# One semaphore wait per step operation, loops that begin at slot 11, the transposed state in the down bank, and moved VectorE slots, in a recurrent transformer block

## The chip, the core and the metric

The kernel runs on one core of one Trainium2 chip. Its time is the device time of one execution, in microseconds. Five engines run their own instruction streams and meet only at semaphores: TensorE (PE; its weight loads are shown apart as PEld), VectorE (DVE), ScalarE (ACT), GpSimd (POOL) and SyncE (SP, which here issues DMAs).

## What is computed

The input is 4 sequences of 1024 positions with 128 features. The reference, cut to what matters:

```
x = x + 0.5 * ffn(layernorm(x))            # ternary up/down, gelu, rms norms: "pre"
x = x + rnn(layernorm(x))                  # h = tanh(xi + h @ Wh.T + bh), 1024 steps
x = x + 0.5 * ffn(layernorm(x))            # "post"
x = x + 0.5 * L1_ffn(layernorm(x))         # attention output is scattered, then a layer norm
x = x + L1_attn(layernorm(x))              # windows of 8 differences, weighted by guides
x = x + 0.5 * L1_ffn(layernorm(x))
```

Only the second line goes from step to step: step t needs h of step t-1 for its 4 sequences. All else works on whole positions.

## The kernel before, in words

The 4096 rows (time by sequence) are cut into 32 tiles of 128 rows. A tile is 32 time steps of 4 sequences. Every engine walks through tiles r and steps ("slots") k = 0 to 31. In each slot it does the step of the recurrence, and then a hand-written piece of the work on other tiles: `fill(r, par, k)` lists, engine by engine, what stands at slot k. Four groups of pieces are in flight at once: "pre" (the first feed-forward of tile r+1), "first" (the second feed-forward of the tile whose recurrence has just ended), "traj" (the window stage of the tile before that) and "last" (the final norm, one tile later still).

The step is computed in high precision from parts. In order, for step k:

- PE adds `wh_low · h_near(k-1)` to bank ZP (`ahead_step`), and ACT takes its tanh as the 16-bit `guess(k)` (`foresee`).
- PE adds three products of `guess(k-1)` to bank Z, and then `wh_low · h_lo(k-1)` (`low_step`), which completes Z.
- ACT takes tanh of Z twice, as `HF` in fp32 and as `h_near` in 16 bits (`step`).
- DVE subtracts: `h_lo(k) = HF(k) - guess(k)` (`step` on DVE).

Two rings of dependences close over this: h_near to ZP to guess and Z to HF to h_near, and HF to h_lo to Z to HF. The order on an engine is the order in which the program is written, so a piece of `fill` that is late holds the next step on that engine.

DVE's step has these two waits ahead of one subtraction, and PE's `ahead_step` has the like for guess and near:

```
dve.wait_ge(guess_ready, r * STEPS + (k + 1))
dve.wait_ge(h_ready, r * STEPS + (k + 1))
nc.vector.tensor_tensor(h_lo[par][:, cols], HF[:, cols], guess[par][:, cols], ALU.subtract)
```

Tiles 0 to 3 and the last ones are written out; the ones between run in a hardware loop with two tiles in its body (`Fori`), in every engine. In the loop, semaphore values come from a register, so each engine also runs a register operation per step. Before the change every engine's loop begins at slot 0 of tile 4 and ends behind slot 31 of tile 29: 13 passes, 12 branches back.

PSUM bank TA holds two things: T (transposes, 128 columns) and A (window products, 129 columns). Bank DN holds the down product and the squares of the feed-forwards.

Of the kernel before, what the change touches and what calls it, by code (L numbers as in the profile page):

```python
# [22 lines left out]
P = 128  # L23
# [18 lines left out]
FIRST_LOOP, END_LOOP = 4, 30  # L42


def build(nc, x, wup_t, wdown_t, wi_t, wh_t, b_i, b_h, guides, ln_g, ln_b, ident32, ident16, diag_mask,
          window_mats, window_eps, out):
    ctx = ExitStack()
    with ctx:  # L48
# [228 lines left out]
        def _(pool):  # L277
# [40 lines left out]
            def fill(r, par, k, only=None):  # L318
# [40 lines left out]
                if k == 21 and pre:  # L359
                    root(ln_r[:], ln_mv[:, 2:3], p_mhalf[:], "lnve", "lnr", n_pre)  # L360
# [26 lines left out]
        def _(act):  # L387
# [33 lines left out]
            def fill(r, par, k, only=None):  # L421
                pre, first, traj, last = stages(r, only)
                n_pre, n_a, n_b, n_c = r + 2, r, r - 1, r - 2
                if k == 6 and pre:
                    high(F["pre"]["a_hi"][:], T, "prexsT", "prea_hi", n_pre)
                if k == 8 and first:
                    high(F["post"]["a_hi"][:], T, "postxsT", "posta_hi", n_a)
                if k == 9 and pre:
                    gelu_high("pre", n_pre, 0)
                if k == 10 and pre:  # L430
                    gelu_full("pre", n_pre, 0)
                if k == 11 and pre:
# [20 lines left out]
                if k == 20 and traj:  # L453
# [10 lines left out]
            def iteration(r, par, rnn=True):  # L464
                for k in range(STEPS):
                    if rnn:
                        step(r, par, k)
                    fill(r, par, k)
                    if rnn and k + 1 < STEPS:
                        foresee(r, par, k + 1)  # L470
                    elif not (isinstance(r, int) and r + 1 == TILES) and k + 1 == STEPS:
                        foresee(r + 1, 1 - par, 0)
# [3 lines left out]
            iteration(-1, 1, rnn=False)  # L476
            for r in range(FIRST_LOOP):
                iteration(r, r % 2)
# [3 lines left out]
            for r in range(END_LOOP, TILES):  # L482
                iteration(r, r % 2)
# [5 lines left out]
        def _(dve):  # L489
            def step(r, par, k):  # L490

                cols = slice(BATCH * k, BATCH * k + BATCH)
                dve.wait_ge(guess_ready, r * STEPS + (k + 1))
# [69 lines left out]
            def fill(r, par, k, only=None):  # L563
# [9 lines left out]
                if k == 1:  # L573
                    if pre:
                        aggr(fp["mv"][:, 0:2], fp["bn"][:], "prebn", "premv", n_pre)
                    if first:
                        after(dve, "hT", n_a)
                        nc.vector.tensor_tensor(x2[pa][:], T, x1[pa][:], ALU.add).then_inc(S["x2"], 1)
                    if pre:
                        add_eps(fp["mv"], "premv", "preve", n_pre)  # L580
# [10 lines left out]
                if k == 3:  # L591
                    if last:
# [3 lines left out]
                                                ALU.max).then_inc(S["wden"], 1)  # L596
                    if first:
                        add_eps(fa["mv"], "postmv", "postve", n_a)
                    if pre:
                        ffn_den("pre", n_pre)  # L600
# [71 lines left out]
                if k == 18:  # L672
                    if traj:
                        low(u_lo[:], T, u_hi[:], "uhi", "ulo", n_b)
                    if pre:
                        out_den("pre", n_pre)
                if k == 19 and pre:
                    out_scale("pre", n_pre)
                    ffn_out("pre", n_pre, x1[1 - par][:], tile_of(r + 1))
                if k == 20 and pre:  # L680
                    after(dve, "prey", n_pre)
                    stats(ln_bn[:], x1[1 - par][:], "lnbn")
                    aggr(ln_mv[:, 0:2], ln_bn[:], "lnbn", "lnmv", n_pre)
                if k == 21:
                    if pre:
                        add_eps(ln_mv, "lnmv", "lnve", n_pre)
                    if traj:
                        after(dve, "th", n_b)
                        nc.vector.tensor_scalar(omt[:], th[:], -1.0, 1.0, ALU.mult, ALU.add).then_inc(S["omt"], 1)
                if k in (22, 24) and traj:  # L690
# [56 lines left out]
            def iteration(r, par, rnn=True):  # L747
                for k in range(STEPS):
                    if rnn:
                        step(r, par, k)  # L750
                    if isinstance(r, int) and r == -1:
                        first_tile(k)
                    if isinstance(r, int) and r == 0:
                        prepare_guides(k)
                    fill(r, par, k)
# [111 lines left out]
            iteration(-1, 1, rnn=False)  # L867
            for r in range(FIRST_LOOP):
                iteration(r, r % 2)
            with dve.Fori(FIRST_LOOP, END_LOOP, 2) as r:  # L870
                iteration(r, 0)
                iteration(r + 1, 1)
            for r in range(END_LOOP, TILES):
                iteration(r, r % 2)
# [5 lines left out]
        def _(pe):  # L880
# [14 lines left out]
            def ahead_step(r, par, k):  # L895
# [3 lines left out]
                pe.wait_ge(guess_ready, r * STEPS + k)  # L899
# [72 lines left out]
            def fill(r, par, k, only=None):  # L972
# [3 lines left out]
                if k == 0 and first:  # L976
                    if isinstance(r, int) and r == 1:
                        pe.wait_ge(S["gprep"], 17)
# [23 lines left out]
                if k == 5 and pre:  # L1002
                    transpose(F["pre"]["xs"][:], "prexs", "prexsT", r + 2,
                              [("x5", r - 2), ("x2", r), ("xnlo", r + 1), ("ulo", r - 2)])
                if k == 7 and first:
                    transpose(F["post"]["xs"][:], "postxs", "postxsT", r,
                              [("prea_lo", r + 2), ("x5", r - 2), ("x2", r), ("ulo", r - 2)])
# [12 lines left out]
                if k == 12 and pre:  # L1020
                    for i in range(4):
                        down("pre", r + 2, i, [("posty", r - 1)])
# [9 lines left out]
                if k == 17 and traj:  # L1032
                    transpose(unit[:], "unit", "unitT", r - 1,
                              [("posta_lo", r), ("prea_lo", r + 2), ("x5", r - 2), ("x2", r)])
# [52 lines left out]
            def iteration(r, par, rnn=True):  # L1087
                for k in range(STEPS):
                    opening = isinstance(r, int) and r == 0 and k == 0
                    if rnn and k == 0:  # L1090
                        copied = input_copy(r, k)
                        if opening:
                            copied.then_inc(zp_ready, 1)
                    if rnn and not opening:
                        ahead_step(r, par, k)
                        low_step(r, par, k)
                    if k:
                        fill(r, par, k - 1)

            pe.wait_ge(S["in_id"], 16)  # L1100
            iteration(-1, 1, rnn=False)
            for r in range(FIRST_LOOP):
                if r == 0:
                    pe.wait_ge(S["in_i16"], 16)
                if r == 1:
                    pe.wait_ge(S["in_c"], 32)
                iteration(r, r % 2)
            with pe.Fori(FIRST_LOOP, END_LOOP, 2) as r:
                iteration(r, 0)
                iteration(r + 1, 1)  # L1110
            for r in range(END_LOOP, TILES):
                iteration(r, r % 2)
# [66 lines left out]
```

## Time and profile before

| | |
|---|---|
| time, median of 3 runs (lowest to highest) | 831.22 us (829.32 to 832.07) |
| the profiled execution: its time, and its span | 829.44 us, 827.1 us |
| busy: PE, DVE, ACT, POOL | 71%, 67%, 61%, 39% |
| granted TensorE clock over the span | 1.00 (full, 2.4 GHz) |
| first and last HF of the recurrence | 19.8 and 788.2 us from the span's start |

No engine is busy for more than 71% of the span, so it is the chain from step to step that must be read, not the busy shares. The last 39 us are the stages of the last three tiles, with no recurrence beside them. Some rows further down end in brackets: the idle time of the engine just before the instruction, and which instruction ended it; "issue" there means that nothing the profile shows ended it. A row whose engine is DVEq or PEldq is an instruction that only the engine's sequencer executes.

### The profile page before, as it was taken

How to read it: one execution, taken by the hardware profiler on the slowest of the kernel's cores; microseconds unless marked ns; L12 is line 12 of the kernel's file. 1: busy time of each engine (PE TensorE's matmuls, PEld its weight loads, DVE VectorE, ACT ScalarE, POOL GpSimd, SP SyncE). 2: the span in 40 equal slices, each digit the busy share in tenths (PEclk: the TensorE clock that was granted, in tenths of full speed). 3: DMA queues.
4: the chain of work that ended last, by engine and by line, in shares of the span. 5: the costliest groups of instructions: out<-in, count | busy, mean ns of one | idle time of the engine just before them, and what ended most of it. 6: DMA issues, size and time to landing. Idle time of an engine off the chain costs nothing. (4 is left out here: it accounts for less than half of the span.)

```text
span 827.1 us, 27910 instructions
## 1 busy us (share of the span) xinstructions
PE 586.6 (71%) x7139; PEld 384.9 (47%) x7139; DVE 557.8 (67%) x3208; ACT 502.6 (61%) x3650; POOL 326.3 (39%) x595
## 2 busy tenths in 40 slices
PE   3677777677776768867677886767777676888631
PEld 2445455455454445544454554545455454555420
DVE  5446777667676767767676776777677676677664
ACT  1566666566665656666566676656666565676621
POOL 1324434344443334444333444434344343444342
DMA  6000000000000000000000000000000000000000
GB/s 168 2 2 6 9 8 6 6 7 7 8 7 5 6 5 7 7 8 7 5 4 8 7 7 8 7 2 7 7 7 7 8 4 4 7 7 9 9 6 10
DMA packets 15570, 8.57 MB, mean 10 GB/s; under 512 B 1330, under 2 KB 15348, under 8 KB 15476
## 3 DMA queue, kind: packets, MB, share of 16 engines
q1 hardware_dynamic: 15476, 7.67, 3.3%
q14 instruction: 79, 0.65, 0.3%
q8 instruction: 15, 0.25, 0.1%
HBM read 3.48 MB, written 2.10 MB: 7 GB/s over the span
## 5 line engine op out<-in xcount | busy, mean ns | idle before, releaser
L402 ACT ACTIVATE guess<-ZP 128x4 f16<-128x4 f32 x1024 | 176.4, 172 | 206.4 <-PE ZP L882 189.3
L495 DVE TENSOR_TENSOR h_lo<-HF,guess 128x4 f16<-128x4 f32 x1024 | 164.7, 161 | 195.0 <-ACT HF L395 130.3
L882 PE MATMUL ZP<-h_near,wh_low 128*128 128x4 f16 x1023 | 168.2, 164 | 155.5 <-ACT h_near L396 148.5
L882 PEld LDWEIGHTS ZP<-h_near,wh_low 128*128 128x128 f16 x1023 | 106.1, 104 | 341.1 <-ACT guess L402 264.4
L882 PE MATMUL Z<-guess,wh_parts 128*128 128x4 f16 x3069 | 226.5, 167 | 0.0
L882 PE MATMUL Z<-h_lo,wh_low 128*128 128x4 f16 x1023 | 179.1, 175 | 33.8 <-DVE h_lo L495 32.5
L395 ACT ACTIVATE HF<-Z 128x4 f32<-128x4 f32 x1024 | 162.0, 158 | 41.7 <-PE Z L882 37.6
L396 ACT ACTIVATE h_near<-Z 128x4 f16<-128x4 f32 x1024 | 173.5, 169 | 0.0
L882 PEld LDWEIGHTS Z<-guess,wh_parts 128*128 128x128 bf16 x3069 | 161.5, 105 | 0.0
L882 PEld LDWEIGHTS Z<-h_lo,wh_low 128*128 128x128 f16 x1023 | 105.5, 103 | 38.1 <-DVE h_lo L495 37.1
L316 POOL TENSOR_TENSOR n_r<-n_mv,p_mhalf 128x1 f32<-128x1 f32 x64 | 34.8, 544 | 149.2 <-DVE n_mv L515 149.2
L310 POOL TENSOR_TENSOR pre_g_parts<-pre_g,pre_g_parts 128x256 f16<-128x256 f32 x64 | 43.2, 676 | 33.9 <-ACT pre_g L418 33.9
L316 POOL TENSOR_TENSOR post_rms<-post_ss,p_half 128x1 f32<-128x1 f32 x32 | 17.3, 542 | 81.1 <-DVE post_junk L542 81.1
L310 POOL TENSOR_TENSOR post_g_parts<-post_g,post_g_parts 128x256 f16<-128x256 f32 x64 | 41.4, 664 | 0.5 <-ACT post_g L418 0.5
L882 PE MATMUL DN<-down_w,pre_g_parts 128*128 128x128 f16 x256 | 37.6, 302 | 1.6 <-POOL pre_g_parts L310 1.6
L882 PE MATMUL DN<-down_w,post_g_parts 128*128 128x128 f16 x256 | 37.5, 301 | 1.6 <-POOL post_g_parts L310 1.6
L882 PE MATMUL DN<-pre_g_parts 128*128 128x256 f16 x128 | 37.5, 399 | 0.0
L882 PE MATMUL DN<-post_g_parts 128*128 128x256 f16 x128 | 37.5, 399 | 0.0
L882 PE MATMUL U<-pre_a_lo,up_w 128*128 128x128 f16 x128 | 36.8, 314 | 0.0
L316 POOL TENSOR_TENSOR e_r<-e_mv,p_mhalf 128x1 f32<-128x1 f32 x32 | 18.5, 579 | 43.7 <-DVE e_mv L509 43.7
L882 PE MATMUL U<-pre_a_hi,up_w 128*128 128x128 f16 x128 | 33.8, 291 | 1.7 <-DVE up_w L773 1.7
L323 POOL TENSOR_TENSOR n_ug<-n_u,half_g 128x128 f32<-128x128 f32 x32 | 14.5, 454 | 51.2 <-DVE n_u L520 51.2
(194 smaller groups left out, 1382.5 us busy)
## 6 DMA issues: line engine op xcount, KB each, us to landing
result<-X SPq DMA_DIRECT2D x32, 64.0 KB, 1.6
emb_before<-emb SPq DMA_DIRECT2D x32, 62.0 KB
X<-x SPq DMA_DIRECT2D x3, 512.0 KB, 6.7
emb_before<-emb SPq DMA_DIRECT2D x32, 2.0 KB
X<-x SPq DMA_DIRECT2D x1, 448.0 KB, 3.6
w<-w_up_t SPq DMA_DIRECT2D x1, 256.0 KB, 2.9
w<-w_down_t SPq DMA_DIRECT2D x1, 256.0 KB, 3.3
wmats<-window_mats SPq DMA_DIRECT2D x1, 192.0 KB, 4.4
```

The lines of the kernel that those rows point to most:

```text
L310: nc.gpsimd.tensor_tensor(f["g_parts"][:, b, 1, :], f["g"][:, half * 256:half * 256 + 256].rearrange("p (b c) -> p b c", b=2), f["g_parts" ...
L316: nc.gpsimd.tensor_tensor(dst, src, exponent, ALU.pow).then_inc(S[made], 1)
L323: nc.gpsimd.tensor_tensor(N1["ug"][:], N1["u"][:], half_g[:], ALU.mult).then_inc(S["n1ug"], 1)
L395: nc.scalar.activation(HF[:, cols], Z[par][:, cols], ACT.Tanh).then_inc(h_ready, 1)
L396: nc.scalar.activation(h_near[par][:, cols], Z[par][:, cols], ACT.Tanh).then_inc(near_ready, 1)
L402: nc.scalar.activation(guess[par][:, cols], ZP[:, cols], ACT.Tanh).then_inc(guess_ready, 1)
L495: nc.vector.tensor_tensor(h_lo[par][:, cols], HF[:, cols], guess[par][:, cols], ALU.subtract).then_inc(hlo_ready, 1)
L882: return nc.tensor.matmul(dst, stationary, moving, start=start, stop=stop, skip_group_check=True)
```

## The change

- DVE's subtraction waits for `h` alone, and PE's `ahead_step` for `near` alone. ACT works in order: guess(k) is written ahead of HF(k), and guess(k-1) ahead of h_near(k-1).
- The loops of ACT, DVE and PE begin and end at slot 11 (PE: 12, since its fill stands one slot later): a new function `turn` does the fill of slot k and then the step of k+1. POOL and SP still loop from slot 0. `END_LOOP` goes from 30 to 28: 12 passes and 11 branches back, two more tiles are written out.
- The transposed state (`hT`, two products of guess and h_lo with the identity) goes to DN instead of T, and DVE adds x2 from there. The waits that kept T free change with it; PE's window product moves from slot 2 to slot 1.
- DVE: `wden` from slot 3 to the end of slot 2, and the order in slot 3; `out_den` from 18 to 19, `ffn_out` from 19 to 20, the statistics behind it from 20 to 21, `add_eps` from 21 to 22. With these ACT's `th` goes from 20 to 21 and POOL's root for `lnr` from 21 to 22.

The core of the diff:

```
-FIRST_LOOP, END_LOOP = 4, 30
+FIRST_LOOP, END_LOOP = 4, 28
+TURN = 11
...
             def step(r, par, k):     # DVE
-                dve.wait_ge(guess_ready, r * STEPS + (k + 1))
                 dve.wait_ge(h_ready, r * STEPS + (k + 1))
...
             def ahead_step(r, par, k):     # PE
-                pe.wait_ge(guess_ready, r * STEPS + k)
                 pe.wait_ge(near_ready, r * STEPS + k)
...
+            def turn(r, par, k):     # DVE
+                fill(r, par, k)
+                n, side = (r, par) if k + 1 < STEPS else (r + 1, 1 - par)
+                if not isinstance(n, int) or 0 <= n < TILES:
+                    step(n, side, (k + 1) % STEPS)
...
             with dve.Fori(FIRST_LOOP, END_LOOP, 2) as r:
-                iteration(r, 0)
-                iteration(r + 1, 1)
+                for k in range(TURN, STEPS):
+                    turn(r, 0, k)
+                for k in range(STEPS):
+                    turn(r + 1, 1, k)
+                for k in range(TURN):
+                    turn(r + 2, 0, k)
...
                 if k == 0 and first:     # PE
-                    free([("v", r - 2), ("xnlo", r + 1), ("ulo", r - 2), ("posta_lo", r - 1)])
+                    free([("posty", r - 1), ("prey", r + 1)])
-                    mm(T, guess[pa][:], id16[:], True, False)
-                    mm(T, h_lo[pa][:], id16[:], False, True).then_inc(S["hT"], 1)
+                    mm(DN[:, 0:P], guess[pa][:], id16[:], True, False)
+                    mm(DN[:, 0:P], h_lo[pa][:], id16[:], False, True).then_inc(S["hT"], 1)
-                if k == 2 and last:
+                if k == 1 and last:
-                    free([("x2", r)])
...
-                if k == 18:     # DVE
-                    if traj:
-                        low(u_lo[:], T, u_hi[:], "uhi", "ulo", n_b)
-                    if pre:
-                        out_den("pre", n_pre)
+                if k == 18 and traj:
+                    low(u_lo[:], T, u_hi[:], "uhi", "ulo", n_b)
                 if k == 19 and pre:
+                    out_den("pre", n_pre)
                     out_scale("pre", n_pre)
```

Three places of the instruction order show what moves. First PE at the opening of a tile inside the loop: the step's products (ZP, Z), the transposed state and the window products. Before:

```order
L882 MATMUL ZP<-h_near,wh_low 128x4 [waits near,guess]
L882 MATMUL Z<-guess,wh_parts 128x4 x3
L882 MATMUL Z<-h_lo,wh_low 128x4 [waits hlo]
L181 REGISTER_ALU
L882 MATMUL TA<-id,guess 128x128 [waits v]
L882 MATMUL TA<-id,h_lo 128x128
```

And now:

```order
L897 MATMUL ZP<-h_near,wh_low 128x4 [waits near]
L897 MATMUL Z<-guess,wh_parts 128x4 x3
L897 MATMUL Z<-h_lo,wh_low 128x4 [waits hlo]
L897 MATMUL DN<-id,guess 128x128 [waits post_y]
L897 MATMUL DN<-id,h_lo 128x128
L914 REGISTER_ALU
L897 MATMUL ZP<-h_near,wh_low 128x4 [waits near]
L897 MATMUL Z<-guess,wh_parts 128x4 x3
L897 MATMUL Z<-h_lo,wh_low 128x4 [waits hlo]
L897 MATMUL TA<-v_hi,wmats 128x129 [waits vlo]
```

The step's first product waits for one semaphore instead of two, the state goes to DN, and the window products stand one step earlier. Second DVE at slots 2 and 3: `post` and `pre` are the feed-forwards, wden, wrec and wscale the scale of the window sum. Before:

```order
L495 TENSOR_TENSOR h_lo<-HF,guess 128x4 [waits h,guess]
L499 BN_STATS post_bn<-x 128x6 [waits x2]
L588 TENSOR_TENSOR x<-n_ug,n_xb 128x128 [waits n1xb,n1ug]
L504 BN_AGGR post_mv<-post_bn 128x2 [waits post_bn]
...
L495 TENSOR_TENSOR h_lo<-HF,guess 128x4 [waits h,guess]
...
L595 TENSOR_TENSOR wden<-TA,weps 128x1 [waits win]
L509 TENSOR_SCALAR post_mv<-post_mv 128x1 [waits post_mv]
L530 SCALAR_TENSOR_TENSOR pre_den<-pre_sd 128x1 [waits pre_sd]
```

And now:

```order
L501 TENSOR_TENSOR h_lo<-HF,guess 128x4 [waits h]
L505 BN_STATS post_bn<-x 128x6 [waits x2]
L594 TENSOR_TENSOR x<-n_ug,n_xb 128x128 [waits n1xb,n1ug]
L510 BN_AGGR post_mv<-post_bn 128x2 [waits post_bn]
L600 TENSOR_TENSOR wden<-TA,weps 128x1 [waits win]
L501 TENSOR_TENSOR h_lo<-HF,guess 128x4 [waits h]
L536 SCALAR_TENSOR_TENSOR pre_den<-pre_sd 128x1 [waits pre_sd]
L515 TENSOR_SCALAR post_mv<-post_mv 128x1 [waits post_mv]
```

`wden` now stands ahead of the subtraction of step 3 and no longer behind it. Third DVE at the head of its loop. Before, the body opens with step 0:

```order
L744 SCALAR_TENSOR_TENSOR v_lo<-v_hi,v 128x129 [waits vhi]
L870 UNCONDITIONAL_BRANCH
L870 ISA
L495 TENSOR_TENSOR h_lo<-HF,guess 128x4 [waits h,guess]
L499 ISA
L499 BN_STATS pre_bn<-X 128x6
```

And now it opens with step 12 (the subtraction behind the branch), two steps ahead of `X`:

```order
L501 TENSOR_TENSOR h_lo<-HF,guess 128x4 [waits h]
L878 UNCONDITIONAL_BRANCH
L878 ISA
L501 TENSOR_TENSOR h_lo<-HF,guess 128x4 [waits h]
L182 ISA
L655 TENSOR_TENSOR diff<-emb,emb_before 128x128 [waits shift]
L500 REGISTER_ALU
L501 TENSOR_TENSOR h_lo<-HF,guess 128x4 [waits h]
L182 REGISTER_ALU
L659 ISA [waits n2xb,n2ug]
L659 TENSOR_TENSOR X<-n_ug,n_xb 128x128
```

Counted in the compiled instruction streams (64 bytes an instruction), the loop bodies are these:

| engine | before: first to last (length) | now: first to last (length) |
|---|---|---|
| DVE | 522 to 878 (357) | 440 to 733 (294) |
| ACT | 464 to 774 (311) | 504 to 814 (311) |
| PE | 1927 to 2973 (1047) | 1962 to 2942 (981) |

## Rows read from the trace of the kernel before

**Rows 1.** The page, instruction queue: packets, MB, share of 16 engines' span.

```profile
q14 instruction: 79, 0.65, 0.3%
```

**Rows 2.** One line of the program: HF; count, durations, first and last start.

```profile
L395 ACT ACTIVATE HF<-Z x1024: 158/158/183, 19.8 to 788.2; 128x4 f32<-128x4 f32 x171
```

**Rows 3.** Waits: engine, line, releaser: us in total, times, longest us.

```profile
DVE h_lo L495 <- issue: 39.2, 25, 3.0
```

**Rows 4.** Timeline of an ordinary step: start, duration, engine, line, instruction [idle before].

```profile
400.32 0.16 ACT L395 ACTIVATE HF<-Z 128x4 f32<-128x4 f32 x1
...
400.39 0.17 ACT L396 ACTIVATE h_near<-Z 128x4 f16<-128x4 f32 x1
400.58 0.16 DVE L495 TENSOR_TENSOR h_lo<-HF,guess 128x4 f16<-128x4 f32 x1
...
400.70 0.16 PE L882 MATMUL ZP<-h_near,wh_low 128*128 128x4 f16 x1 [0.42 <-ACT h_near L396]
...
400.81 0.17 PE L882 MATMUL Z<-h_lo,wh_low 128*128 128x4 f16 x1
...
401.02 0.16 ACT L395 ACTIVATE HF<-Z 128x4 f32<-128x4 f32 x1
```

**Rows 5.** What stands on the two wait lines, L494 (DVE) and L900 (PE).

```profile
L494 DVEq EVENT_SEMAPHORE  x1024: 21/21/21, 20.0 to 788.4; - x171
...
L900 PEldq EVENT_SEMAPHORE  x1023: 51/51/51, 20.1 to 787.7; - x171
```

**Rows 6.** Timeline, slot 31: the copy of v on ACT, and v_lo on DVE.

```profile
401.28 0.16 DVE L495 TENSOR_TENSOR h_lo<-HF,guess 128x4 f16<-128x4 f32 x1
...
401.41 0.32 ACT L406 ACTIVATE v_hi<-v 128x129 f16<-128x129 f32 x1 [0.16 <-DVE v L741]
...
401.76 0.30 DVE L744 SCALAR_TENSOR_TENSOR v_lo<-v_hi,v 128x129 f16<-128x129 f16 x1 [0.32 <-ACT v_hi L406]
```

**Rows 7.** Timeline of DVE in slots 2 to 5 of another tile.

```profile
283.22 0.16 DVE L495 TENSOR_TENSOR h_lo<-HF,guess 128x4 f16<-128x4 f32 x1 [0.22 <-ACT HF L395]
...
283.74 0.18 DVE L504 BATCH_NORM_AGGREGATE post_mv<-post_bn 128x2 f32<-128x6 f32 x1
283.92 0.16 DVE L495 TENSOR_TENSOR h_lo<-HF,guess 128x4 f16<-128x4 f32 x1
...
284.73 0.16 DVE L495 TENSOR_TENSOR h_lo<-HF,guess 128x4 f16<-128x4 f32 x1
...
285.43 0.16 DVE L495 TENSOR_TENSOR h_lo<-HF,guess 128x4 f16<-128x4 f32 x1
285.51 0.15 DVE L530 SCALAR_TENSOR_TENSOR post_den<-post_sd 128x1 f32<-128x1 f32 x1
```

**Rows 8.** Timeline, the same tile's slots 5 and 8.

```profile
286.02 0.18 DVE L504 BATCH_NORM_AGGREGATE e_mv<-e_bn 128x2 f32<-128x6 f32 x1
...
287.13 0.17 PE L882 MATMUL Z<-h_lo,wh_low 128*128 128x4 f16 x1
...
287.70 0.28 ACT L406 ACTIVATE post_a_hi<-TA 128x128 f16<-128x128 f32 x1
...
288.04 0.28 DVE L524 TENSOR_TENSOR post_a_lo<-TA,post_a_hi 128x128 f16<-128x128 f32 x1
```

**Rows 9.** Timeline of DVE at one branch back, and at the next pass's end.

```profile
304.23 0.30 DVE L744 SCALAR_TENSOR_TENSOR v_lo<-v_hi,v 128x129 f16<-128x129 f16 x1 [0.32 <-ACT v_hi L406]
307.30 0.16 DVE L495 TENSOR_TENSOR h_lo<-HF,guess 128x4 f16<-128x4 f32 x1 [2.77 <-issue]
...
312.75 0.16 DVE L495 TENSOR_TENSOR h_lo<-HF,guess 128x4 f16<-128x4 f32 x1 [0.39 <-issue]
...
352.98 0.30 DVE L744 SCALAR_TENSOR_TENSOR v_lo<-v_hi,v 128x129 f16<-128x129 f16 x1 [0.32 <-ACT v_hi L406]
```

**Rows 10.** DMA, 304.0 to 309.5 us in 40 slices of 0.14 us: only instruction packets.

```profile
GB/s 0 0 0 0 0 0 0 0 0 60 0 0 0 0 0 0 0 0 0 0 0 0 0 0 0 0 0 60 0 0 0 0 0 0 0 0 0 0 0 0
```

**Rows 11.** DMA over one pass of the loop, 304.2 to 353.0 us.

```profile
q14 instruction: 5, 0.04, 0.3%
```

More of the change, by code:

```diff
@@ L358, in fill @@
                     g_low("post", n_a, 1)
-                if k == 21 and pre:
+                if k == 22 and pre:
                     root(ln_r[:], ln_mv[:, 2:3], p_mhalf[:], "lnve", "lnr", n_pre)
@@ L452, in fill @@
                     gelu_full("post", n_a, 1)
-                if k == 20 and traj:
+                if k == 21 and traj:
                     after(act, "dots", n_b)
@@ L462, in fill @@
                     high(v_hi[par][:], v[:], "v", "vhi", n_b, 1.0 / LO)
[L464 to L472, printed above, removed]
+            def turn(r, par, k):
+                fill(r, par, k)
+                n, side = (r, par) if k + 1 < STEPS else (r + 1, 1 - par)
+                if not isinstance(n, int) or 0 <= n < TILES:
+                    foresee(n, side, (k + 1) % STEPS)
+                    step(n, side, (k + 1) % STEPS)
             act.wait_ge(S["ones"], 1)
             nc.scalar.activation(warm[:], ones32[:, 0:1], ACT.Gelu)
-            iteration(-1, 1, rnn=False)
-            for r in range(FIRST_LOOP):
-                iteration(r, r % 2)
-            with act.Fori(FIRST_LOOP, END_LOOP, 2) as r:
-                iteration(r, 0)
-                iteration(r + 1, 1)
-            for r in range(END_LOOP, TILES):
-                iteration(r, r % 2)
+            for r in range(-1, FIRST_LOOP):
+                for k in range(STEPS):
+                    turn(r, r % 2, k)
+            for k in range(TURN):
+                turn(FIRST_LOOP, 0, k)
+            with act.Fori(FIRST_LOOP, END_LOOP, 2) as r:
+                for k in range(TURN, STEPS):
+                    turn(r, 0, k)
+                for k in range(STEPS):
+                    turn(r + 1, 1, k)
+                for k in range(TURN):
+                    turn(r + 2, 0, k)
+            for k in range(TURN, STEPS):
+                turn(END_LOOP, 0, k)
+            for r in range(END_LOOP + 1, TILES):
+                for k in range(STEPS):
+                    turn(r, r % 2, k)
             for r, stage, k in after_recurrence():
@@ L689, in fill @@
                         nc.vector.tensor_scalar(omt[:], th[:], -1.0, 1.0, ALU.mult, ALU.add).then_inc(S["omt"], 1)
+                    if pre:
+                        aggr(ln_mv[:, 0:2], ln_bn[:], "lnbn", "lnmv", n_pre)
+                if k == 22 and pre:
+                    add_eps(ln_mv, "lnmv", "lnve", n_pre)
                 if k in (22, 24) and traj:
@@ L745, in fill, with turn @@
                                                    ALU.add).then_inc(S["vlo"], 1)
[L747 to L755, printed above, removed]
+            def turn(r, par, k):
+                if isinstance(r, int) and r == -1:
+                    first_tile(k)
+                if isinstance(r, int) and r == 0:
+                    prepare_guides(k)
+                fill(r, par, k)
+                n, side = (r, par) if k + 1 < STEPS else (r + 1, 1 - par)
+                if not isinstance(n, int) or 0 <= n < TILES:
+                    step(n, side, (k + 1) % STEPS)
             def sum_weights(loaded, i):
@@ L866, in _ @@
             nc.vector.memset(ones32[:], 1.0).then_inc(S["ones"], 1)
-            iteration(-1, 1, rnn=False)
-            for r in range(FIRST_LOOP):
-                iteration(r, r % 2)
-            with dve.Fori(FIRST_LOOP, END_LOOP, 2) as r:
[L871 to L874, printed above, removed]
+            for r in range(-1, FIRST_LOOP):
+                for k in range(STEPS):
+                    turn(r, r % 2, k)
+            for k in range(TURN):
+                turn(FIRST_LOOP, 0, k)
+            with dve.Fori(FIRST_LOOP, END_LOOP, 2) as r:
+                for k in range(TURN, STEPS):
+                    turn(r, 0, k)
+                for k in range(STEPS):
+                    turn(r + 1, 1, k)
+                for k in range(TURN):
+                    turn(r + 2, 0, k)
+            for k in range(TURN, STEPS):
+                turn(END_LOOP, 0, k)
+            for r in range(END_LOOP + 1, TILES):
+                for k in range(STEPS):
+                    turn(r, r % 2, k)
             for r, stage, k in after_recurrence():
@@ L1100, in _, with turn @@
[L1100 to L1107, printed above, removed]
-            with pe.Fori(FIRST_LOOP, END_LOOP, 2) as r:
[L1109 to L1112, printed above, removed]
+            def turn(r, par, k):
+                opening = isinstance(r, int) and r == 0 and k == 0
+                if opening:
+                    pe.wait_ge(S["in_i16"], 16)
+                    input_copy(r, k).then_inc(zp_ready, 1)
+                elif k == 0 and not (isinstance(r, int) and r == -1):
+                    input_copy(r, k)
+                if isinstance(r, int) and r == 1 and k == 0:
+                    pe.wait_ge(S["in_c"], 32)
+                if not opening and not (isinstance(r, int) and r == -1):
+                    ahead_step(r, par, k)
+                    low_step(r, par, k)
+                if k:
+                    fill(r, par, k - 1)
@@ new lines, in _ @@
+            pe.wait_ge(S["in_id"], 16)
+            for r in range(-1, FIRST_LOOP):
+                for k in range(STEPS):
+                    turn(r, r % 2, k)
+            for k in range(TURN + 1):
+                turn(FIRST_LOOP, 0, k)
+            with pe.Fori(FIRST_LOOP, END_LOOP, 2) as r:
+                for k in range(TURN + 1, STEPS):
+                    turn(r, 0, k)
+                for k in range(STEPS):
+                    turn(r + 1, 1, k)
+                for k in range(TURN + 1):
+                    turn(r + 2, 0, k)
@@ L1113, in _ @@
+            for k in range(TURN + 1, STEPS):
+                turn(END_LOOP, 0, k)
+            for r in range(END_LOOP + 1, TILES):
+                for k in range(STEPS):
+                    turn(r, r % 2, k)
             for r, stage, k in after_recurrence():
```

39 lines of the change are left out of this document (13 added, 26 removed).

## The prediction

> **What bounds the kernel now.** I read the recurrence's own line first. Between its first and last HF lie 768.4 us for 1023 steps [rows 2], 0.751 us a step; the other 61 us of the 829.44 us execution stand before the first step and behind the last. Then the timeline of an ordinary step: HF to HF is 0.70 us [rows 4]. So ordinary steps hold 1023 x 0.70 = 716 us and some 52 us are extra. The waits give the largest part of these: DVE's subtraction sat idle 25 times for 39.2 us with nothing seen to end it, at worst 3.0 us [rows 3].
>
> In the ordinary step both rings close at once [rows 4]. Ring A, over DVE: HF ends 400.48, h_lo starts 400.58 (0.10 later), ends 400.74, Z's last product starts 400.81 (0.07), HF follows 0.21 later. Ring B, over ACT: h_near ends 400.56, ZP starts 400.70 (0.14), Z's last product 0.11 behind it in PE's order, HF 0.21 later, h_near 0.07 behind HF. The sums: A 0.16+0.10+0.16+0.07+0.21 = 0.70, B 0.07+0.17+0.14+0.11+0.21 = 0.70. Shortening one alone brings nothing.
>
> **The waits.** Each of the two instructions has two waits, and a second wait stands in an instruction of its own: 1024 on DVE's wait line, 1023 on PE's, executed by the sequencer [rows 5]. Those lines are the waits for HF and h_near (L494, L900), the ones that come last; the early wait for guess rides in the subtraction. So the late event first ends the separate instruction and only then is the work released. Where DVE has only one wait on ACT, it starts 0.03 us after ACT's end: v_hi ends 401.73, v_lo starts 401.76 [rows 6]. Ring A's 0.10 becomes 0.03: -0.07. On PE the single wait on h_lo costs 0.07 [rows 4] against 0.14 for h_near: -0.07 for ring B, bounded by nothing gained (0.14 stays) and by 0.11 (if it fell to DVE's 0.03). Both rings come to 0.63 us. Between the ends I take 0.63: the row nearest in kind is PE's own 0.07, and ring A holds 0.63 even if B gets shorter. 1023 x 0.07 = 71.6 us, less what follows.
>
> **Steps that cannot shrink to 0.63.** DVE works in order, and an instruction with nothing to wait for starts about 0.08 us before the end of the one ahead (h_lo 285.43 to 285.59, post_den 285.51) [rows 7]. Without the separate wait h_lo can do so as well, so a step's floor is the end of its last fill, less 0.08.
> - Slot 2: post_mv ends 0.70 after h_lo (283.22 to 283.92) [rows 7]; `wden`, as small as post_den, comes behind it, 0.15 overlapping by 0.08 at each end. Floor 0.69 to 0.70: +0.07 over 0.63. In exchange slot 3, 0.81 before (283.92 to 284.73) [rows 7], loses `wden` and its wait for PE, and fits.
> - Slot 5: e_mv ends 286.20, h_lo was 285.43 [rows 7, 8]. Floor 0.69: +0.06.
> - Slots 8, 18 and 25 have a transpose on PE, a copy on ACT and a subtraction on DVE behind each other, which no removed wait shortens. In slot 8 Z's product starts 287.13 and the copy ends 287.98, 0.85 later; the subtraction adds 0.03+0.28-0.08 = 0.23, so 1.08 [rows 8]. The new h_lo stands 0.21+0.16+0.03 = 0.40 behind Z, so the floor is 0.68: +0.05 each.
> - Slot 31: v_hi ends 0.45 after h_lo, v_lo adds 0.03+0.30-0.08: 0.70, +0.07. Since v_hi waits for v of slot 30 [rows 6], slot 30 is full as well: +0.05, an estimate somewhat under slot 31's.
>
> These are 0.40 us a tile. Before, slot 3 exceeded 0.70 by 0.11, slot 5 by 0.07 [rows 7, 8], and I add 0.04 for slot 19, where `out_den` still stood: 0.22. So 0.18 x 32 = 6 us are given back: 71.6 - 6 = 65 us. The bounds are 0 (work ahead of a floor shortens too) and 12 us (full slots push each other). The other moves I put at nothing: PE's products and ACT's `th` go into gaps that the neighbouring slots leave, DVE reads hT a step after PE makes it, and the roots of POOL that `out_den` and the layer norm wait for get a further slot. Without that cover a root would be late by what the two steps between have shrunk, 2 x 0.07 x 32 = 4 us in all.
>
> **The branch back.** From v_lo to the first h_lo of the next pass go 3.07 us [rows 9], with two instruction packets, at 305.3 and 307.8 us, and nothing else moving [rows 10]. From v_lo to v_lo a pass takes 48.75 us (304.23 to 352.98) [rows 9]: 64 ordinary steps are 44.8, twice 0.22 belongs to the full slots, so 3.5 us a pass go to fetching and to what follows it, 12 x 3.5 = 42 us. A pass fetches five packets [rows 11] of 0.65 MB / 79 = 8.2 KB [rows 1], 128 instructions of 64 bytes. The small gap of 0.39 us at 312.75 [rows 9] is where the 576th of DVE's instructions follows the 575th; so block edges lie at 64 plus multiples of 128. DVE's old body (522 to 878) touches four blocks, fetches ahead a fifth, and finds its head gone. ACT's (464 to 774) touches three, and its packets are not among the five: two belong to the branch, three to DVE's edges. I read this as room for four blocks.
>
> The new DVE body, 440 to 733, is shorter but badly placed: 440 lies eight instructions ahead of the edge at 448, and the body touches four blocks again (edges 448, 576, 704). I therefore expect the miss to stay, and to cost more: first 3.07 - 0.63 = 2.44 us; then, eight instructions on, h_lo(14) lies in the next block. Its packet came 2.45 us behind the first [rows 10], and h_lo 307.30 followed its packet by 2.0 us; so the second block serves at about 2.45 after the first h_lo, plus 0.2 for `X` ahead of h_lo(14), where two steps want 1.26: 1.39 us more. The edges at 576 and 704 each fall on a subtraction; 0 to 0.39 us, I take 0.12, since the sequencer now need not stand at a separate wait first. 11 x 3.83 + 12 x 0.24 = 45 us, against 42: 3 us lost.
>
> The Trainium skill, Runtime: NRT & Kernel Launch, "Instruction fetch mechanics", gives blocks of 256 instructions, two of them resident, and a fetch only for a branch out of that window. With edges at 320 and 576 the new body would touch two and stay resident. The packets here are half that size [rows 1], so I don't put the sum on it; its outcome is the first rival.
>
> **Sum.** 829.4 - 65 + 3 = 767.4 us on the profiled execution's terms; the median of the runs shown lies 1.8 us above that execution, so 769 us.
>
> **Rivals.**
> - *The body stays resident.* It is shorter (294) than ACT's 311, which never stalls; if length rather than the place of edges decides, the branch costs no more than an edge's gap (0.39 [rows 9], I take 0.26) and the edges 0.24: 12 x 0.5 = 6 us instead of 45, so 769 - 39 = 730. Against it: the 0.39 us gap fixes the edge, and old DVE and ACT bodies fit the count by blocks.
> - *The change doesn't do what it says on PE.* If h_near to ZP stays near 0.14 (the weights' load, not the separate wait, holding it), ring B holds the step at 0.70 and only full slots gain: 829 + 3 - 4 + 1.8 = 830 at worst, 800 if half stays. For it: no row shows a product of PE that waits for ACT alone. Against: h_lo to Z, also with a load, takes 0.07.
> - *Slower: every edge becomes a full miss.* If after the branch the eight-instruction block breaks fetching ahead, four blocks a pass cost 2.9 us each: 11.6 x 11 = 128 us against 42, and 829 - 65 + 86 + 1.8 = 852. It decides from 2.4 us an edge on. Against it: edges behind the branch cost at most 0.39 now.
>
> **How the numbers follow.** Forecast 769: 0.70; its own range 755 to 790 (steps of 0.63 to 0.64, 6 to 12 us given back, roots late, the second fetch between hidden and full). Resident: 0.18. PE's share only partly gained, 790 to 825: 0.08, of which 0.03 at no change. Slower: 0.02; another 0.02 is left for the unforeseen on either side. The range 724 to 795 takes in both likely cases. Faster by over 0.3% (what a measurement of this kernel can tell) 0.95, within 0.3% 0.03, slower 0.02.
>
> **What would show it.** Right: HF to HF of 0.63 in ordinary steps, h_lo 0.03 behind HF, ZP 0.07 to 0.08 behind h_near; no separate wait on the step's lines; 11 idle times of 2.3 to 3 us on DVE at h_lo(12) with a second of 1 to 1.5 us two steps on, and five or six instruction packets a pass. No packets inside the loop would mean the resident rival; steps still at 0.70 would mean that PE's wait was never the price; more idle time at slots 2, 5 and 31 than 0.1 us each would mean that DVE has become the bound.

## The result, and the profile after

The changed kernel takes 778.4 us (median of 4 runs, 777.11 to 778.73) against 831.43 for the kernel before beside it: a ratio of 0.936, 95% interval 0.934 to 0.938. The forecast was 769. The mechanism held and the sum came out 9 us short. The place of the new loop, which the forecast priced at 45 us, is indeed worth 43: by the experiments below that much is still to be had by moving one loop 40 instructions.

The recurrence's own line, as [rows 2]: from 768.4 us between first and last HF to 717.8, 0.702 us a step.

```profile
L396 ACT ACTIVATE HF<-Z x1024: 158/158/183, 19.6 to 737.4; 128x4 f32<-128x4 f32 x171
```

The ordinary step, as [rows 4] (timeline: start, duration, engine, line, instruction):

```profile
362.78 0.16 ACT L396 ACTIVATE HF<-Z 128x4 f32<-128x4 f32 x1
362.85 0.17 ACT L397 ACTIVATE h_near<-Z 128x4 f16<-128x4 f32 x1
...
362.97 0.16 DVE L501 TENSOR_TENSOR h_lo<-HF,guess 128x4 f16<-128x4 f32 x1 [0.21 <-ACT HF L396]
...
363.07 0.19 PE L897 MATMUL ZP<-h_near,wh_low 128*128 128x4 f16 x1 [0.33 <-ACT h_near L397]
...
363.20 0.17 PE L897 MATMUL Z<-h_lo,wh_low 128*128 128x4 f16 x1
...
363.41 0.16 ACT L396 ACTIVATE HF<-Z 128x4 f32<-128x4 f32 x1
```

HF to HF is 0.63 us. HF ends 362.94 and h_lo starts 0.03 later (0.10 before); h_near ends 363.02 and ZP starts 0.05 later (0.14 before). The separate waits are gone: of PE's 1023 [rows 5] the profile has one left, which belongs to tile 1's start.

```profile
L914 PEldq EVENT_SEMAPHORE  x1: 51/51/51, 40.6 to 40.6; - x1
```

DVE's waits, as [rows 3] (releaser; us in total, times, longest):

```profile
DVE h_lo L501 <- issue: 32.2, 11, 3.1
DVE X L659 <- issue: 18.7, 12, 1.9
```

That is 51 us in which DVE waited for nothing that the profile shows, against 39.2 on `h_lo` before [rows 3] (46.8 with `pre_bn` and `xn`, 4.5 and 3.1). They stand behind the branch back, as [rows 9]:

```profile
384.31 0.16 DVE L501 TENSOR_TENSOR h_lo<-HF,guess 128x4 f16<-128x4 f32 x1 [0.22 <-ACT HF L396]
387.31 0.16 DVE L501 TENSOR_TENSOR h_lo<-HF,guess 128x4 f16<-128x4 f32 x1 [2.84 <-issue]
387.43 0.29 DVE L655 TENSOR_TENSOR diff<-emb,emb_before 128x128 f32<-128x128 f32 x1
387.94 0.16 DVE L501 TENSOR_TENSOR h_lo<-HF,guess 128x4 f16<-128x4 f32 x1 [0.22 <-ACT HF L396]
389.64 0.29 DVE L659 TENSOR_TENSOR X<-n_ug,n_xb 128x128 f32 x1 [1.53 <-issue]
389.85 0.15 DVE L501 TENSOR_TENSOR h_lo<-HF,guess 128x4 f16<-128x4 f32 x1
```

From h_lo to h_lo over the branch go 3.00 us, then 0.63, and then 1.91, with `X` late by 1.53 us for no work that the profile shows. DMA over 384.12 to 391.08 us, in 40 slices of 0.17 us, as [rows 10]: the first four slices are data, the three single slices of 47 are instruction packets, and the first two of these, at 385.4 and 387.9 us, come about 1.8 us ahead of the late `h_lo` and the late `X`. A pass still fetches five packets, as [rows 11]:

```profile
GB/s 82 94 82 21 0 0 0 47 0 0 0 0 0 0 0 0 0 0 0 0 0 47 0 0 0 0 0 0 0 0 0 0 0 0 47 0 0 0 0 9
...
q14 instruction: 5, 0.04, 0.3%
```

### The profile page after: what moved, and what is told of

It is laid out like the page before. It is cut to its first block and busy times, and to the rows that moved or that the text cites. A ratio compares the mean times of both kernels' runs of the same rounds, so it can differ in the third digit from the quotient of the medians.

```text
span 776.7 us, 25624 instructions
## 1 busy us (share of the span) xinstructions
PE 572.0 (74%) x7139; PEld 384.9 (50%) x7139; DVE 548.5 (71%) x3208; ACT 493.2 (63%) x3650; POOL 325.9 (42%) x595
## 5 line engine op out<-in xcount | busy, mean ns | idle before, releaser
L897 PE MATMUL ZP<-h_near,wh_low 128*128 128x4 f16 x1023 | 193.3, 189 | 113.9 <-ACT h_near L397 107.8
L897 PEld LDWEIGHTS ZP<-h_near,wh_low 128*128 128x128 f16 x1023 | 108.6, 106 | 282.5 <-ACT h_near L397 248.1
L897 PEld LDWEIGHTS Z<-guess,wh_parts 128*128 128x128 bf16 x3069 | 176.5, 110 | 0.0
L397 ACT ACTIVATE h_near<-Z 128x4 f16<-128x4 f32 x1024 | 175.4, 171 | 0.0
L348 POOL TENSOR_TENSOR vn<-unit,c 128x128 f32<-128x128 f32 x32 | 12.8, 399 | 61.0 <-DVE c L675 61.0
```

The lines of the kernel that those rows point to most:

```text
L348: nc.gpsimd.tensor_tensor(vn[:], unit[:], c1[:].to_broadcast([P, D]), ALU.mult).then_inc(S["vn"], 1)
L397: nc.scalar.activation(h_near[par][:, cols], Z[par][:, cols], ACT.Tanh).then_inc(near_ready, 1)
L897: return nc.tensor.matmul(dst, stationary, moving, start=start, stop=stop, skip_group_check=True)
```

## The experiments

"Block" below means 128 of DVE's or ACT's instructions, with edges at 64 plus multiples of 128, as the prediction read them. Times are medians of 4 runs (5 in the last two); the kernel before, run beside them on the same chip, had 829.7 to 832.0. The first, second, third and seventh run stood beside each other, and so did the fourth and the eighth to tenth, the fifth and eleventh, the sixth and last. A difference between runs of two such groups is good to some 2 us, for the kernel before moved by 2.4 us between them.

**Where the loop lies.** First run: the changed kernel, loops begun at slot 0.

```
-TURN = 11
+TURN = 0
```

> The changed kernel with its loops begun at slot 0 of a tile (TURN = 0) instead of slot 11; nothing else differs. DVE's body then runs from instruction 395 to 687 and touches three blocks of 128 (edges at 64 plus multiples of 128), ACT's 466 to 775 three too; in the changed kernel DVE's 440 to 733 touches four. Theory (place of the edges decides): the body stays resident, no instruction packets inside the loop, the stall of 2.2 us at slot 13 and the 1.3 us at slot 15 behind each of 11 branches back go, and the half microsecond at an edge in the other tile of a pass: 778 - 11 x 3.7 - 12 x 0.6 = 730 us, 726 to 740. Rival (length decides, 293 instructions are too many either way): the miss stays, 770 to 782 us, with two stalls of DVE behind each branch in slots 0 to 3.

Measured: 732.7 us, ratio 0.880 (0.879 to 0.882). Second and third: the same kernel with 24 or 56 instructions of no use ahead of the loop, in DVE's idle start.

```
 nc.vector.memset(ones32[:], 1.0).then_inc(S["ones"], 1)
+for i in range(24):          # third run: 56
+    nc.vector.memset(pad[:, i:i + 1], 0.0)
```

> The kernel of the run before (loops begun at slot 0) with 24 memsets of one column each on DVE at the very start, where DVE waits for the input anyway. They stand outside the loop: the loop's length, order and waits are the same, only its place moves by 24 instructions, to 419 to 711, across the edge at 704, so that it touches four blocks. Theory (place of the edges): the miss comes back, about 3.5 us at each of 11 branches and small gaps at edges, 765 to 780 us. Rival (length or something else of TURN decides): the same time as the run before within 3 us.

> The same with 56 memsets instead of 24: DVE's loop runs from 451 to 743, three instructions behind the edge at 448, and touches three blocks again. Theory (place of the edges): resident again, the time of the kernel with no memsets within 3 us (726 to 742), though 32 instructions more are executed than in the run with 24. Rival (each memset ahead costs, or the later place costs): at or above the run with 24 memsets.

Measured: 766.3 us with 24 (ratio 0.921, 0.919 to 0.922), 731.4 with 56 (0.879, 0.877 to 0.880). Of each kernel the page's instruction queue (packets, MB, share), and DVE's wait behind the branch (us in total, times, longest). Begun at slot 0:

```profile
q14 instruction: 22, 0.18, 0.1%
...
DVE pre_bn L505 <- issue: 3.1, 11, 0.3
```

With 24 memsets, body 419 to 711:

```profile
q14 instruction: 78, 0.64, 0.3%
...
DVE pre_bn L506 <- issue: 28.9, 11, 2.8
```

With 56, body 451 to 743:

```profile
q14 instruction: 23, 0.19, 0.1%
...
DVE pre_bn L506 <- issue: 3.0, 11, 0.3
```

So 24 instructions outside the loop bring back 56 packets and 26 us of idle DVE, and 32 more take both away again. The other 8 of the 33.6 us are four steps of each pass, slot 4 of the even tile and slots 1, 30 and 31 of the odd, which take 0.12 to 0.26 us longer than without memsets. The loops are equally long (293), so length doesn't decide, nor TURN by itself, nor the memsets' own time. On DVE a body that touches three blocks stays; one that touches four is fetched anew at every branch.

Fourth, the kernel before, moved in the same way:

```
 nc.vector.memset(ones32[:], 1.0).then_inc(S["ones"], 1)
+for i in range(60):
+    nc.vector.memset(pad[:, i:i + 1], 0.0)
```

> The kernel before, with 60 memsets of one column each on DVE at the very start, outside the loop; waits, order and the loop's slots are those of before. DVE's body moves from 522..878 to 582..938 and touches three blocks of 128 instead of four. Theory (place of the edges): the stalls of 2.8 us at each of 12 branches back and the small ones at edges go: 39 us of idle time on h_lo less 0.3 us that is left at each branch, 791 to 798 us. Rival (length decides; 357 instructions are too many anywhere, or the memsets cost their own time): 829 to 836 us.

Measured: 795.9 us, ratio 0.958 (0.956 to 0.959); 19 packets in the whole execution where there were 79 [rows 1]. So 35.4 us of the kernel before were its loop's place.

Fifth, ACT's body across an edge instead of DVE's:

```
-TURN = 11
+TURN = 16
```

> The changed kernel with its loops begun at slot 16. DVE's body is then 451 to 743 and touches three blocks, as in the run with 56 memsets; ACT's body is 528 to 839, eight instructions past the edge at 832, and touches four. Theory (the place of the edges decides, on every engine): now ACT is the engine that finds its head gone, about 3 us at each of 11 branches, with instruction packets inside the loop again and idle time on ACT instead of DVE: 755 to 780 us. Rival (only DVE has too little room, or only DVE's fetch is exposed): 728 to 736 us.

Measured: 758.7 us, ratio 0.913 (0.911 to 0.914). The idle time has changed engine:

```profile
q14 instruction: 77, 0.63, 0.3%
...
ACT post_g L419 <- issue: 26.4, 11, 2.6
```

ACT's body is 312 instructions, one or two more than in the runs where it never stalls; eight of them past an edge cost 26 us. Sixth, the changed kernel itself with 40 memsets, which lift DVE's body from 440..733 to 480..773:

> The changed kernel itself, TURN = 11, with 40 memsets of one column on DVE at the very start, outside the loop. DVE's body moves from 440..733 to 480..773 and touches three blocks instead of four. Theory (place of the edges): the stalls at slots 13 and 15 and the odd tiles' 0.5 us at slot 14 go, 46 to 49 us in all, 728 to 733 us; what is left of the branch falls into slots in which DVE has room, so perhaps 1 to 3 us under the run begun at slot 0 (732.7). Rival: 778 us.

Measured: 735.3 us, 43.1 us less than without them, but 2.7 more than begun at slot 0, where I had expected less. What is left of the branch isn't free in slots where DVE has room (DVE's two subtractions; ACT's waits for nothing that the profile shows):

```profile
363.96 0.16 DVE L502 TENSOR_TENSOR h_lo<-HF,guess 128x4 f16<-128x4 f32 x1 [0.21 <-ACT HF L397]
364.77 0.16 DVE L502 TENSOR_TENSOR h_lo<-HF,guess 128x4 f16<-128x4 f32 x1 [0.65 <-ACT HF L397]
...
ACT pre_g_parts L414 <- issue: 2.4, 11, 0.2
```

Here the subtraction over the branch comes after 0.81 us instead of 0.63, held by HF and not by DVE: ACT, whose branch falls into the same slot, stood still for 0.2 us there, 11 times in the run. Yet this isn't the 2.7 us. A steady pass takes 42.02 us here and 41.94 begun at slot 0. Of the 2.5 us between the two profiled executions only 1.2 lie in tiles 4 to 27; the others lie behind them, in the last four tiles and the stages after the recurrence. Why, no run shows.

PE's body of 981 instructions (1962 to 2942) touches nine such blocks, and in this run the steady passes fetch no packet at all. So PE has more room; how much wasn't measured.

**The two waits.** Seventh, both put back, with the changed kernel's other edits kept:

```
+dve.wait_ge(guess_ready, r * STEPS + (k + 1))
 dve.wait_ge(h_ready, r * STEPS + (k + 1))
...
+pe.wait_ge(guess_ready, r * STEPS + k)
 pe.wait_ge(near_ready, r * STEPS + k)
```

> The changed kernel, TURN = 11 kept, with both removed waits put back (guess ahead of h_lo on DVE, guess ahead of ZP on PE); all other moves stay. DVE's body, 580 to 937, then touches three blocks, so that the loop should stay resident and the run shows the waits alone beside the kernel begun at slot 0. Theory: ordinary steps of 0.70 us again, 1023 x 0.07 = 72 us less what full slots (0.05 to 0.1 us each, 8 to 10 a tile) hide of it, 15 to 20 us: 50 to 60 us above the run begun at slot 0, 780 to 795 us. Rival (the waits are not the price, the gain of the change comes from the loop): within 15 us of the run begun at slot 0. If the block count is wrong: 815 to 840 us.

Measured: 795.0 us. Its body is resident (25 packets in all), so the kernel to set it against is the resident one with the same TURN, 735.3: the two waits cost 59.6 us, or 57 when each is taken as a ratio to the kernel before beside it. Eighth, the kernel before with nothing but those two lines deleted:

> The kernel before, with nothing but the two waits for guess taken out (DVE ahead of h_lo, PE ahead of ZP); loops begin where they did, hT stays in its old bank, no slot moves. DVE's body becomes 394 to 686, three blocks. Theory (waits 62 us as between the two runs begun resident, resident loop 36 us, the change's other moves worth nothing): 732 us, the time of the changed kernel begun at slot 0. If the moves of hT and of VectorE's slots gain, this is slower, 735 to 745; if they cost (I suspect 0.1 us a tile in the slot behind the moved ffn_out), 726 to 731.

Measured: 737.0 us, ratio 0.887 (0.885 to 0.888). Against the kernel before made resident (795.9) the waits are worth 58.8 us; against the changed kernel begun at slot 0 (732.7), the moves of hT and of VectorE's slots gain 4.4 us. In this run slots 3 and 18 take 0.80 and 0.81 us from h_lo to h_lo; with `wden` and `out_den` moved out of them they take 0.63 and 0.68.

Ninth and tenth, one of the two lines put back alone (the DVE line with TURN = 11, the PE line with TURN = 0; both bodies resident):

> The changed kernel, TURN = 11, with only DVE's wait for guess put back ahead of h_lo; PE's stays out. DVE's body is 580 to 937, three blocks, resident. Theory (two rings, each must close in 0.63): ring A over DVE is 0.70 again, ordinary steps 0.70, the time within 6 us of the run with both waits (795). Rival (PE's wait is the price, DVE's is hidden beside the path over PE): near 735 to 745 us.

> The changed kernel begun at slot 0, with only PE's wait for guess put back ahead of ZP; DVE's stays out. DVE's body is 395 to 687, resident. Theory (two rings): ring B over ACT is 0.70 again, ordinary steps 0.69 to 0.70, 785 to 796 us. Rival (DVE's wait is the price): 733 to 745 us.

Measured: 794.3 us with DVE's wait, 775.7 with PE's. DVE's wait alone, an ordinary step:

```profile
375.58 0.16 ACT L396 ACTIVATE HF<-Z 128x4 f32<-128x4 f32 x1
...
375.65 0.17 ACT L397 ACTIVATE h_near<-Z 128x4 f16<-128x4 f32 x1
...
375.84 0.16 DVE L502 TENSOR_TENSOR h_lo<-HF,guess 128x4 f16<-128x4 f32 x1
375.87 0.10 PEld L898 LDWEIGHTS ZP<-h_near,wh_low 128*128 128x128 f16 x1 [0.36 <-ACT h_near L397]
...
376.28 0.16 ACT L396 ACTIVATE HF<-Z 128x4 f32<-128x4 f32 x1
```

PE's wait alone, likewise:

```profile
366.66 0.16 ACT L396 ACTIVATE HF<-Z 128x4 f32<-128x4 f32 x1
366.73 0.17 ACT L397 ACTIVATE h_near<-Z 128x4 f16<-128x4 f32 x1
...
366.85 0.16 DVE L501 TENSOR_TENSOR h_lo<-HF,guess 128x4 f16<-128x4 f32 x1
...
367.04 0.16 PE L897 MATMUL ZP<-h_near,wh_low 128*128 128x4 f16 x1
...
367.35 0.16 ACT L396 ACTIVATE HF<-Z 128x4 f32<-128x4 f32 x1
```

With DVE's wait h_lo starts 0.10 behind HF and the step is 0.70, though ZP's load follows h_near after 0.05. With PE's, h_lo starts 0.03 behind HF, ZP 0.14 behind h_near, and the step is 0.69. Each ring holds the step by itself; the longer one, over DVE, hides the other wholly (794.3 against 795.0). The run with PE's wait took 10 us less than I had expected, though its step is as expected: at 0.69 nearly every full slot fits, while at 0.63 they stand out. Shortening the step uncovers them, and that is the part of the gain that is given back.

**The full slots.** Eleventh, three slots relieved, from the kernel begun at slot 0:

```
-                    if first:                                  # k == 8
-                        low(fa["a_lo"][:], T, fa["a_hi"][:], "posta_hi", "posta_lo", n_a)
+                if k == 9 and first:
+                    low(fa["a_lo"][:], T, fa["a_hi"][:], "posta_hi", "posta_lo", n_a)
...
-                if k == 31 and traj:                           # v_lo in fill
+                if k == 31 and stages(r)[2]:                   # in turn, behind step(n, side, 0)
+                    lower(r, par)
...
-                if k in (20, 21) and first:
-                    for i in range(4 * k - 80, 4 * k - 76):
+                if k in (20, 21, 22) and first:
+                    for i in ((0, 1, 2), (3, 4, 5, 6), (7,))[k - 20]:
                         down("post", r, i, [("prey", r + 2)])
```

> The changed kernel begun at slot 0, with three of its full slots relieved: DVE's v_lo stands behind the next tile's first subtraction instead of ahead of it (slot 31 was 0.09 us over 0.63), post_a_lo goes from slot 8 to the empty slot 9 (0.05), and PE's eight products of the second down projection are spread 3, 4, 1 over slots 20 to 22 instead of 4, 4, since those of slot 20 wait for the moved ffn_out to read DN and then stand ahead of ZP (0.11). Theory: 0.09 + 0.05 + about 0.08 = 0.22 us a tile, 30 tiles: 6 to 7 us under the run begun at slot 0 (732.7), 724 to 728 us. Rival (the floors are set elsewhere, and the work pushes the slots it goes to): 730 to 736 us.

Measured: 734.5 us, 1.9 more than the kernel it started from (another group), and not the 6 to 7 less of the theory. Slot 31 went from 0.73 to 0.64 and slot 21 from 0.75 to 0.63. Slot 8 stayed at 0.69 with the subtraction gone from it. Slot 0 of a tile without a branch went from 0.63 to 0.94:

```profile
378.37 0.45 POOL L370 TENSOR_TENSOR n_xb<-x,half_b 128x128 f32<-128x128 f32 x1
378.40 0.16 DVE L501 TENSOR_TENSOR h_lo<-HF,guess 128x4 f16<-128x4 f32 x1 [0.48 <-ACT HF L396]
378.48 0.50 DVE L753 SCALAR_TENSOR_TENSOR v_lo<-v_hi,v 128x129 f16<-128x129 f16 x1
378.89 0.28 DVE L505 BATCH_NORM_STATS2 pre_bn<-X 128x6 f32 x1
379.10 0.32 DVE L526 TENSOR_SCALAR n_u<-x,n_mv,n_r 128x128 f32<-128x128 f32 x1
379.34 0.15 DVE L501 TENSOR_TENSOR h_lo<-HF,guess 128x4 f16<-128x4 f32 x1
```

v_lo takes 0.50 us here instead of 0.30 [rows 6] and pushes two more instructions behind it. POOL's `n_xb` runs beside it for 0.34 us; but it did so for 0.21 us in the kernel before and in the changed one too, where v_lo took 0.30, so `n_xb` alone doesn't explain it and the cause stays open. The last run keeps only the spread of PE's products, on the kernel with 40 memsets:

> The same, and PE's eight products of the second down projection spread 3, 4, 1 over slots 20 to 22 instead of 4, 4. In the run with three slots relieved this took slot 21 from 0.75 to 0.63 us and put 0.03 us on slot 23, while the other two edits gave nothing (slot 8 stayed) or cost 0.3 us a tile (slot 0). Theory (the products that wait for the moved ffn_out hold ZP): 0.08 us x 31 tiles = 2.5 us under the run with 40 memsets alone. Rival (the freed time is lost at the next full slot): within 1 us of it.

Measured: 733.0 us, 2.3 less (ratios 0.8836, 0.8824 to 0.8848, and 0.8864, 0.8852 to 0.8876). What it removes, in the changed kernel (PE and DVE in slots 20 and 21):

```profile
415.27 0.34 DVE L566 SCALAR_TENSOR_TENSOR x<-DN,pre_rs,X 128x128 f32<-128x128 f32 x1
...
415.67 0.61 PE L897 MATMUL DN<-down_w,post_g_parts 128*128 128x128 f16 x4
...
415.75 0.17 ACT L397 ACTIVATE h_near<-Z 128x4 f16<-128x4 f32 x1
...
416.07 0.21 PE L897 MATMUL ZP<-h_near,wh_low 128*128 128x4 f16 x1
```

And with three products there instead of four:

```profile
389.93 0.34 DVE L567 SCALAR_TENSOR_TENSOR x<-DN,pre_rs,X 128x128 f32<-128x128 f32 x1
...
390.33 0.50 PE L900 MATMUL DN<-down_w,post_g_parts 128*128 128x128 f16 x3
...
390.42 0.17 ACT L398 ACTIVATE h_near<-Z 128x4 f16<-128x4 f32 x1
...
390.64 0.20 PE L900 MATMUL ZP<-h_near,wh_low 128*128 128x4 f16 x1
```

The four products of `down` may not write DN before `ffn_out` has read it. The change moved `ffn_out` from slot 19 to 20, so they start 0.06 us behind its end (415.61), and ZP comes 0.40 us behind their start although h_near was done at 415.92. With three products ZP comes 0.31 behind their start, which is 0.05 behind the end of h_near (390.59), as in an ordinary step.

The fastest kernel measured is the changed one begun at slot 0 with 56 memsets: 731.4 us, 47 under the changed kernel and 100 under the one before.

## Why the prediction was right, and where its sum was off

**The ordinary step: right.** 0.63 us was forecast and measured, with the two latencies at 0.03 and 0.05 (0.03 and 0.07 forecast). The prediction's sentence that shortening one ring alone brings nothing is half right: with PE's wait alone taken out the time stays (795.0 to 794.3), with DVE's alone taken out the step falls to 0.69 and the time by some 17 us (795.0 to 775.7, of which 2.7 go with the loop's start at slot 0). Ring A was the longer one by 0.01 us, which rows rounded to hundredths don't show.

**The full slots: right in kind, one missed.** The forecast named slots 2, 5, 8, 18, 25, 30 and 31. Measured in a tile without a branch of the kernel begun at slot 0, from h_lo to h_lo: slot 5 0.70 (forecast 0.69), slots 8, 18 and 25 0.68 to 0.69 (0.68), slot 31 0.73 (0.70), slot 2 0.66 (0.70), slot 30 0.63 (0.68) with slot 29 at 0.66. Slot 8's cause was wrong, for the time stayed when its subtraction left: the number came out right for another reason, and the trace has ZP there right behind two products of U, which I didn't test. Missed was what `ffn_out` does to PE: slot 21 takes 0.75, and 0.63 in the eighth run, where `ffn_out` still stands in slot 19. (Slot 20 takes 0.68, but 0.69 there, so the move didn't make it full.) It is the term "the other moves I put at nothing": the cover I named, that PE's products go into gaps, was gone because DN's reader had moved, 2.3 us by the last run. All moves together, those of `wden` and `out_den` included, which the forecast's floors had in already, brought 4.4 us. So waits and moves gave 58.8 + 4.4 = 63.2 us where 65 were forecast.

**The branch back: the miss stayed, and the term was off by 7 us.** This is the term that was mis-sized. Forecast were 42 us for the old loop and 45 for the new one. Measured: 35.4 for the old (831.3 to 795.9), and 43.1 to 45.7 for the new (778.4 to 735.3 or 732.7). The new loop's stalls were worked out well: over the branch 3.00 - 0.63 = 2.4 us (2.44 forecast) and two steps on 1.91 - 0.63 = 1.3 (1.39 forecast). The edge at 576 cost 0.14 us (slot 7 of the odd tile took 0.78 from h_lo to h_lo, 0.63 in the resident kernel), near the 0.12 forecast; at 704, some six slots before the body's end, no slot from there on is more than 0.01 us longer than in the kernel with 40 memsets. But 2.3 us behind that edge's packet `diff` took 0.80 us, in 14 of 32 tiles over 0.45, while its median is 0.29 and the kernel with 40 memsets has one such tile:

```profile
409.54 0.16 DVE L501 TENSOR_TENSOR h_lo<-HF,guess 128x4 f16<-128x4 f32 x1 [0.47 <-ACT HF L396]
409.95 0.80 DVE L655 TENSOR_TENSOR diff<-emb,emb_before 128x128 f32<-128x128 f32 x1 [0.26 <-DMA emb_before<-emb]
410.68 0.15 DVE L501 TENSOR_TENSOR h_lo<-HF,guess 128x4 f16<-128x4 f32 x1
```

That is 0.5 us a pass, 6 us in all, which the forecast did not have. It goes when the body is resident; what stretches `diff`, the fetch or the transfer, no run tells apart. By the profile `diff` waited for the transfer of `emb_before` 13 times here, and 3 times with 40 memsets. That the new loop's 45 us came out so near is therefore in part luck: beside the resident pass of the kernel with 40 memsets the two stalls cost 2.24 + 1.34 = 3.6 us and not 3.83, since a resident branch costs something too, the edges 0.15 and not 0.24, and the 0.5 of `diff` made up for both.

The old loop's price was read too high: I took all that a pass has over 64 ordinary steps and the full slots, 3.5 us, as the fetch's. A resident pass of the same kernel takes 45.98 us, so only 48.75 - 45.98 = 2.8 us were; the rest, a resident branch's own cost, a step of 0.704 and not 0.70 and fuller slots, stays. I compared the new loop with an old one that I had made too dear, and so the change's loss there, 10 us, looked like 3.

**The sum.** 831.4 - 58.8 (waits) - 4.4 (moves) + 45.7 - 35.4 (loop's place) = 778.5. That this meets the 778.4 measured proves nothing, for each term is a difference of the same runs and the sum returns to where it began; it only says where the time lies. Of the 9 us that the forecast lacked, 7 are the branch term and 2 the waits and moves.

**The rivals.** That length decides is refuted by the runs with 24 and 56 memsets. Its outcome, a resident body at 730 us, is real though: the runs at 731 to 735 us show it. That PE's wait isn't the price falls with the tenth run (43 us with it alone put back), and that every edge becomes a full miss with the 0.14 us above. The Trainium skill, Runtime: NRT & Kernel Launch, "Instruction fetch mechanics", gives blocks of 256 instructions, two of them resident. No placing of such edges fits: the old body (522 to 878) would have to cross two edges and the bodies 580 to 937 and 451 to 743 only one, while 419 to 711 would have to cross two and 395 to 687 one. (Edges 256 apart that cut 419 to 711 twice lie at 420 to 455 and 676 to 711, and these cut 522 to 878 only once.) With 128, three blocks touched and a fourth that breaks it, all of these runs agree. They alone, without the gap at 576, leave only 441 to 451 plus multiples of 128 as the place of an edge.

## What to carry to other kernels

- Before reading a loop's branch as a fixed price, count which blocks its body touches on DVE and on ACT, the two engines on which a fourth block was seen to break it here. Forty to sixty idle instructions ahead of the loop, or another slot to begin it, were worth 35 us in one kernel and 43 in the other, beside 59 for the waits.
- Where an engine's order already covers one of two waits, take it out of the ring; but expect the full slots to come out from under the longer step, and look for the PSUM readers that a moved instruction takes with it.
- To price a stall, subtract a pass that doesn't have it, not an ideal pass.

## What was not expected of the hardware

- Eight instructions of ACT's body past an edge cost 2.4 us at each of 11 branches (26.4 us of idle ACT), near the 2.6 of DVE with 24 memsets (28.9 in 11).
- v_lo on DVE took 0.50 us where it stood right behind a subtraction and beside POOL's `n_xb` for 0.34 us, and 0.30 us where `n_xb` ran beside it for 0.21; which of these matters wasn't tested.
- A resident loop's branch isn't free: the step over it took 0.89 us begun at slot 0 (`pre_bn` idle 0.3 us, 11 times) and 0.81 begun at slot 11 (ACT idle 0.2), where the other tile's took 0.63.
